# Second mixture: tickets that carry the scores' difference, results scaled where they leave, and a last norm over whole rows with four buffers

### What does this kernel compute?

```python
    def _L1_ffn_ref(x, rw1, rb1, rw2, rb2, ew1, eb1, ew2, eb2):
        ...
        logits = jax.nn.relu(x @ rw1 + rb1) @ rw2 + rb2
        vals, ids = jax.lax.top_k(logits, K)            # K = 2
        probs = jax.nn.softmax(vals, axis=-1)
        ids_f = ids.reshape(N * K)
        probs_f = probs.reshape(N * K)
        xr = jnp.repeat(x.reshape(N, Cx), K, axis=0)
        m = jax.nn.one_hot(ids_f, E, dtype=jnp.int32)
        pos = jnp.cumsum(m, axis=0) - 1
        pos_tok = jnp.take_along_axis(pos, ids_f[:, None], axis=1)[:, 0]
        keep = (pos_tok < CAP).astype(x.dtype)          # CAP = 512
        pos_c = jnp.clip(pos_tok, 0, CAP - 1)
        disp = jnp.zeros((E, CAP, Cx), x.dtype).at[ids_f, pos_c].add(xr * keep[:, None])
        h = jax.nn.relu(jnp.einsum('enc,ech->enh', disp, ew1) + eb1[:, None, :])
        eo = jnp.einsum('enh,ehc->enc', h, ew2) + eb2[:, None, :]
        y = eo[ids_f, pos_c] * (probs_f * keep)[:, None]
        return y.reshape(Bx, Tx, K, Cx).sum(axis=2)
    ...
    x = _layernorm(x + _L1_ffn_ref(x, ...), axis=-1)
    return x
```

### What was edited?

A ticket becomes two words: the number and the difference between the score of this pick and that of the other one. `assign` writes both, for each pick, in place of one copy. `second_in` has rows of 8 bytes. `capped_experts` takes the sigmoid of that difference as the share, and ScalarE multiplies each of the four 128x128 tiles by its column of shares as it copies the result out of PSUM. The shares' computation from `router.lead` is removed. `last_norm` adds the two returned rows to the token's row in two operations over 128x512, without factors, and works with four buffers of everything (LANES = 4) where it had two.

```diff
@@ -127,7 +127,7 @@
     rows_loaded, rows_cleared, n = core.sem("rows_loaded"), core.sem("rows_cleared"), len(ROW_NAMES) * D
     nobody_ready, emptied = core.sem("nobody_ready"), core.sem("emptied")
     with ExitStack() as st:
-        nobody = core.sb("nobody", [P, max(t.shape[0] for t in tickets) // P], I32, st)
+        nobody = core.sb("nobody", [P, max(t.shape[0] * t.shape[1] for t in tickets) // P], I32, st)
         rest = [core.sb(f"row_rest{i}", [1, n], F32, st) for i in range(3)]
         term = [core.sb(f"row_term{i}", [1, n], BF16, st) for i in range(3)]
         with nc.Block() as block:
@@ -139,7 +139,7 @@
                 sp.dma_start(core.cols[:, :], dram["cols"]).then_inc(loaded, 16)
                 sp.wait_ge(nobody_ready, 1)
                 for t in tickets:
-                    sp.dma_start(t.rearrange("(p r) d -> p (r d)", p=P), nobody[:, 0:t.shape[0] // P]).then_inc(emptied, 16)
+                    sp.dma_start(t.rearrange("(p r) d -> p (r d)", p=P), nobody[:, 0:t.shape[0] * t.shape[1] // P].bitcast(F32)).then_inc(emptied, 16)
                 sp.wait_ge(rows_cleared, 1)
                 for i in range(3):
                     sp.wait_ge(split, 2 * i + 1)
@@ -1450,7 +1450,7 @@
             self.sent_rows = [[[sb(f"rows{k}{q}{j}", [P, TG, DW]) for j in range(2)] for q in range(2)] for k in range(2)]
         else:
             self.rows = [[sb(f"rows{q}{j}", [P, GC]) for j in range(2)] for q in range(2)]
-            self.ticket = [[sb(f"ticket{q}{j}", [P, 2 * TG], I32) for j in range(2)] for q in range(2)]
+            self.ticket = [[sb(f"ticket{q}{j}", [P, 2, TG, 2]) for j in range(2)] for q in range(2)]
         self.rT = [sb(f"rT{j}", [P, GC]) for j in range(2)]
         self.high = [sb(f"high{j}", [P, 2, TG]) for j in range(2)]
         self.hit = [sb(f"hit{j}", [P, TG, E]) for j in range(2)]
@@ -1673,7 +1673,10 @@
                     dve.tensor_copy(self.sent_rows[k][q][j][:, :, D].bitcast(I32),
                                     self.numbers[:, bass.ds(g, 1), k * TG:(k + 1) * TG].rearrange("p g t -> p (g t)"))
             else:
-                dve.tensor_copy(self.ticket[q][j][:, :], self.numbers[:, bass.ds(g, 1), :].rearrange("p g c -> p (g c)"))
+                for k in range(2):
+                    dve.tensor_copy(self.ticket[q][j][:, k, :, 0].bitcast(I32),
+                                    self.numbers[:, bass.ds(g, 1), k * TG:(k + 1) * TG].rearrange("p g t -> p (g t)"))
+                    dve.tensor_tensor(self.ticket[q][j][:, k, :, 1], self.high[j][:, k, :], self.high[j][:, 1 - k, :], ALU.subtract)
             dve.tensor_scalar(self.index[q][j][:, :, :], place, float(E * self.region), None, ALU.add).then_inc(self.placed, 1)
 
     def send(self, pool, g, q, j, array, picks=(0, 1)):
@@ -1687,7 +1690,7 @@
         bounds = dict(bounds_check=E * self.region - 1, oob_is_err=False)
         for k in picks:
             for t in range(TG):
-                what = self.sent_rows[k][q][j][:, t, :] if self.carry else self.ticket[q][j][:, k * TG + t:k * TG + t + 1]
+                what = self.sent_rows[k][q][j][:, t, :] if self.carry else self.ticket[q][j][:, k, t, :]
                 pool.indirect_dma_start(array, bass.IndirectOffsetOnAxis(ap=self.index[q][j][:, k, t:t + 1].bitcast(U32), axis=0),
                                         what, None, **bounds).then_inc(self.sent[q][j], 16)
 
...
@@ -2476,7 +2474,7 @@
                 bodies(dve, body)
 
 
-def capped_experts(core, name, router, plan, second_in, row_table, returned):
+def capped_experts(core, name, second_in, row_table, returned):
 
 
 
@@ -2495,9 +2493,9 @@
         b1 = [sb(f"b1{j}", [P, HB]) for j in range(2)]
         b2 = [sb(f"b2{j}", [1, D]) for j in range(2)]
         y = [sb(f"y{j}", [P, GC]) for j in range(2)]
-        e2, total, keep = sb("e2", [P, NG, TG]), sb("total", [P, NG, TG]), sb("keep", [P, NG, 2, TG])
-        ids, ids_f, second = sb("ids", [P, E, TG], I32), sb("ids_f", [P, E, TG]), sb("second", [P, E, TG])
-        rows_f = sb("rows_f", [P, E, TG])
+        listing, share = sb("listing", [P, E, TG, 2]), sb("share", [P, E, TG])
+        share_of = [sb(f"share_of{j}", [P, TG]) for j in range(2)]
+        ids_f, second, rows_f = sb("ids_f", [P, E, TG]), sb("second", [P, E, TG]), sb("rows_f", [P, E, TG])
         row_of = [sb(f"row_of{j}", [P, TG], I32) for j in range(2)]
         back_to = [sb(f"back_to{j}", [P, TG], I32) for j in range(2)]
         ids_loaded, ids_ready, listed, fetching = sem("ids_loaded"), sem("ids_ready"), sem("listed"), sem("fetching")
@@ -2507,7 +2505,7 @@
         x_turned, x_copied, hidden_done = sem("x_turned"), sem("x_copied"), sem("hidden_done")
         h_act, h_dve, out_done, y_ready = sem("h_act"), sem("h_dve"), sem("out_done"), sem("y_ready")
         stored = [sem(f"stored{j}") for j in range(2)]
-        e_ready, step = sem("e_ready"), sem("step")
+        share_ready, shared = sem("share_ready"), sem("shared")
 
         def pairs(eng, body):
             body(0)
@@ -2530,7 +2528,8 @@
                                          (b2[j][:, :], dram["g_eb2"][:, bass.ds(out_col, D)])):
                             sp.dma_start(dst, src).then_inc(w_loaded[j], 16)
 
-                sp.dma_start(ids[:, :, :], second_in.rearrange("(e p t) d -> p e (t d)", p=P, t=TG)).then_inc(ids_loaded, 16)
+                sp.dma_start(listing[:, :, :, :].rearrange("p e t c -> p e (t c)"),
+                             second_in.rearrange("(e p t) c -> p e (t c)", p=P, t=TG)).then_inc(ids_loaded, 16)
                 pairs(sp, body)
 
             @block.gpsimd
@@ -2613,9 +2612,14 @@
                         act.wait_ge(out_done, e + 1)
                         if again(G):
                             act.wait_ge(stored[j], 16 * TG * G)
-                        act.activation(y[j][:, :], bank(j, 1), ACT.Copy).then_inc(y_ready, 1)
-
-                act.activation(e2[:, :, :], router.lead[:, :, :], ACT.Exp).then_inc(e_ready, 1)
+                        act.wait_ge(shared, e + 1)
+                        for t in range(TG):
+                            at = slice(t * D, (t + 1) * D)
+                            i = act.activation(y[j][:, at], bank(j, 1)[:, at], ACT.Copy, scale=share_of[j][:, t:t + 1])
+                        i.then_inc(y_ready, 1)
+
+                act.wait_ge(ids_loaded, 16)
+                act.activation(share[:, :, :], listing[:, :, :, 1], ACT.Sigmoid).then_inc(share_ready, 1)
                 pairs(act, body)
 
             @block.vector
@@ -2629,6 +2633,7 @@
                         if again(G):
                             dve.wait_ge(stored[j], 16 * TG * G)
                         dve.tensor_copy(back_to[j][:, :], ids_f[:, bass.ds(e, 1), :].rearrange("p e t -> p (e t)"))
+                        dve.tensor_copy(share_of[j][:, :], share[:, bass.ds(e, 1), :].rearrange("p e t -> p (e t)")).then_inc(shared, 1)
                         dve.wait_ge(w_loaded[j], 64 * (G + 1))
                         for k in range(2, HB):
                             dve.wait_ge(hidden_done, HB * (2 * G + j) + k + 1)
@@ -2642,7 +2647,7 @@
                     i = dve.memset(xs[j][:, :], 0.0)
                 i.then_inc(blank, 1)
                 dve.wait_ge(ids_loaded, 16)
-                dve.tensor_copy(ids_f[:, :, :], ids[:, :, :]).then_inc(ids_ready, 1)
+                dve.tensor_copy(ids_f[:, :, :], listing[:, :, :, 0].bitcast(I32)).then_inc(ids_ready, 1)
                 dve.wait_ge(ids_ready, 1)
                 dve.tensor_scalar(second[:, :, :], ids_f[:, :, :], float(B * S), float(B * S), ALU.is_ge, ALU.mult)\
                    .then_inc(ids_ready, 1)
@@ -2651,60 +2656,53 @@
                 dve.wait_ge(ids_ready, 3)
                 for j in range(2):
                     row_list(j, j)
-                place = router.place[:, :, :]
-                dve.tensor_scalar(keep[:, :, :, :].rearrange("p g k t -> p g (k t)"), place, 0.0, None, ALU.is_lt)
-                dve.wait_ge(e_ready, 1)
-                dve.tensor_scalar(total[:, :, :], e2[:, :, :], 1.0, None, ALU.add).then_inc(step, 1)
-                dve.wait_ge(step, 1)
-                dve.reciprocal(total[:, :, :], total[:, :, :]).then_inc(step, 1)
-                dve.wait_ge(step, 2)
-                dve.tensor_tensor(e2[:, :, :], e2[:, :, :], total[:, :, :], ALU.mult).then_inc(step, 1)
-                dve.tensor_tensor(plan["share"][:, :, 0, :], total[:, :, :], keep[:, :, 0, :], ALU.mult)
-                dve.wait_ge(step, 3)
-                dve.tensor_tensor(plan["share"][:, :, 1, :], e2[:, :, :], keep[:, :, 1, :], ALU.mult)
+                dve.wait_ge(share_ready, 1)
                 body(0)
                 with dve.Fori(1, E // 2 - 1) as G:
                     body(G)
                 body(E // 2 - 1, last=True)
 
 
-def last_norm(core, name, plan, returned, out):
+def last_norm(core, name, returned, out):
 
     nc = core.nc
     st = ExitStack()
```

(77 more changed lines are left out.)

### What did one profiled run look like?

How to read it: one execution, slowest core, us unless ns; L and a number is a source line. 1 busy time by engine, 2 the same in 40 slices (tenths; PEclk the granted TensorE clock), 3 DMA queues, 4 the chain that set the end, 5 groups by cost and what they waited for, 6 DMA issues and landing times. The chain is left out here.

```text
span 2300.1 us, 45113 instructions
## 1 busy us (share of the span) xinstructions
PE 1831.1 (80%) x15381; PEld 1364.0 (59%) x15381; DVE 1256.0 (55%) x3994; ACT 982.1 (43%) x1719; POOL 604.7 (26%) x652
## 2 busy tenths in 40 slices
PE   5999998799999699598833999999577588871930
PEld 3676776477777477476622999999544344431720
DVE  4666665466666589456642333333389445541137
ACT  2454554356556244355521222222277365551213
POOL 0000000000000011027772333333212036564732
PEclk9999999899999899788856999999888698985975
DMA  3111110211111111001113666666321143301235
GB/s 135 35 36 35 34 36 11 67 36 43 50 36 29 46 63 62 33 33 60 52 46 119 191 190 191 190 194 189 115 57 53 45 122 90 91 21 33 80 95 151
DMA packets 157282, 183.57 MB, mean 80 GB/s; under 512 B 59897, under 2 KB 90213, under 8 KB 156922
## 3 DMA queue, kind: packets, MB, share of 16 engines
q1 hardware_dynamic: 140028, 157.87, 23.6%
q0 software_dynamic: 14848, 20.19, 2.7%
q10 hardware_dynamic: 2304, 4.20, 0.5%
HBM read 112.70 MB, written 37.98 MB: 66 GB/s over the span
## 5 line engine op out<-in xcount | busy, mean ns | idle before, releaser
L2077 POOL DMA_INDIRECT first_out<-gated_y,gated_xs x144 | 139.8, 971 | 282.3 <-DVE gated_y L2181 258.2
L2170 DVE TENSOR_TENSOR gated_hT<-psum,gated_gate 128x512 f32<-128x512 f32 x144 | 99.7, 692 | 207.8 <-PE psum L2113 207.8
L1691 POOL DMA_INDIRECT second_in<-second_ticket,second_index x128 | 125.4, 980 | 103.4 <-DVE second_index L1677 63.2
L2113 PE MATMUL psum<-gated_xT,gated_wg 128*128 128x256 f32 x576 | 149.9, 383 | 1.5 <-DMA gated_wu<-in_e_wu 1.5
L2113 PE MATMUL psum<-gated_xT,gated_wu 128*128 128x256 f32 x576 | 148.7, 381 | 0.0
L2125 PEld LDWEIGHTS psum<-gated_wd,gated_hT 128*128 128x128 f32 x1152 | 139.9, 192 | 4.9 <-DVE gated_hT L2170 1.3
L1691 POOL DMA_INDIRECT first_in<-first_rows,first_index x128 | 126.0, 984 | 62.0 <-issue 37.9
L2125 PE MATMUL psum<-gated_wd,gated_hT 128*128 128x128 f32 x1152 | 140.3, 275 | 0.9 <-DVE gated_hT L2170 0.9
L2155 ACT ACTIVATE gated_gate<-psum 128x512 f32<-128x512 f32 x144 | 86.0, 597 | 124.8 <-PE psum L2113 124.8
L2113 PEld LDWEIGHTS psum<-gated_xT,gated_wu 128*128 128x128 f32 x576 | 110.2, 191 | 15.3
L259 POOL TENSOR_TENSOR rotary_norm_rstd<-rotary_norm_var,half 128x4 f32<-128x4 f32 x16 | 16.2, 1010 | 386.4 <-DVE rotary_norm_var L214 386.4
(11 more groups left out here) (419 smaller groups left out, 4458.6 us busy)
## 6 DMA issues: line engine op xcount, KB each, us to landing
gated_wg<-in_e_wg SPq DMA_DIRECT2D x72, 256.0 KB, 3.1
gated_wu<-in_e_wu SPq DMA_DIRECT2D x72, 256.0 KB, 3.5
gated_wd<-in_e_wd SPq DMA_DIRECT2D x72, 256.0 KB, 2.8
gated_xs<-first_in SPq DMA_DIRECT2D x72, 130.0 KB, 2.4
recurrence_picks_rows<-first_out SPq DMA_DIRECT2D x16, 512.0 KB, 4.0
returned<-context_zeros SPq DMA_DIRECT2D x16, 512.0 KB
last_rows<-returned SPq DMA_DIRECT2D x16, 512.0 KB, 4.3
strided_cT<-in_ctx_last SPq DMA_DIRECT2D x16, 320.0 KB, 3.3
```

The lines of the kernel that those rows point to most:

```text
L1691: pool.indirect_dma_start(array, bass.IndirectOffsetOnAxis(ap=self.index[q][j][:, k, t:t + 1].bitcast(U32), axis=0), what, None, **bounds) ...
L2077: pool.indirect_dma_start(returned, bass.IndirectOffsetOnAxis(ap=xs[u][:, t, D:D + 1].bitcast(U32), axis=0), y[u % 2][:, t, :], None, boun ...
L2113: r = pe.matmul(bank[:, k * BLOCK:(k + 1) * BLOCK], w[:, col:col + P], xT[u % 2][:, :], start=True, stop=True, skip_group_check=True)
L2170: dve.tensor_tensor(hT[u % 2][:, 2 * m:2 * m + 2, :].rearrange("p k q -> p (k q)"), up_bank(m), gate[m][:, :], ALU.mult).then_inc(h_ready, 1)
```

### What were the times without the change?

| quantity | value |
|---|---|
| time, median of 3 runs | 2306.05 us (2304.6 to 2309.8) |
| time of the profiled execution | 2301.89 us |
| its span | 2300.1 us |
| PE busy | 1831.1 us (80%) |
| DVE busy | 1256.0 us (55%) |
| ACT busy | 982.1 us (43%) |
| POOL busy | 604.7 us (26%) |
| last attention with the router, about | 1840 to 2100 us |
| capped experts, about | 2100 to 2218 us |
| last norm | 2218 to 2300 us |

### What was predicted before the run?

It took VectorE to bound the last norm and TensorE, waiting for the index, the router. Its terms, -19.4 + 3.8 + 1.0 + 0.3, about -14 to -15 us, gave 2291.5 us, range 2285 to 2299.

### Faster or slower?

Faster: a run takes 0.74% less time than it did.

The changed kernel took 2289.05 us as the median of 4 runs (2286.03 to 2291.22), beside 2305.32 us (2303.26 to 2309.8) for the kernel before in the same series. The ratio is 0.9926, with a 95% interval of 0.9906 to 0.9946: 16 to 17 us faster. The profiled execution has a span of 2285.8 us, 14.3 us less than that of before.

What follows compares the result with a forecast made beforehand.

Steps and rivals of the forecast that it cites:

- The last norm, forecast at 19.4 us less: Last norm: two 128x512 adds replace eight multiply-adds, 3.3 us a group, 16 times 1.21 us, so 19.4 us less.
- the factor and a gap: Last norm, each group on VectorE: the factor, 0.18 us, and a gap behind it go too.
- Four buffers: room enough, as forecast: Last norm: a group moves 768 KB by DMA in 3.3 us, for which four buffers leave enough room.
- The strongest way to a slower kernel: Last norm at the loads' pace, 5 us a group, router wait up 1 us a pair: 2322 us; chance of slower 0.04.
- The forecast's rate of 233 GB/s: Last norm: DMA rate for 768 KB a group in 3.3 us.
- The router, forecast at 3.8 us more: Router: three more small VectorE operations per group before the index, charged eight times with the last one: 3.8 us more.
- the second group of a pair is placed 0.5 us later: Router: one added operation takes 0.17 us and they overlap by half, delaying the pair's second group 0.5 us.
- The last result's copy, forecast at 1.0 us more: End of the experts: one 0.60 us copy out of PSUM becomes four scaled copies at 0.41 us, 1.0 us more.
- Between the experts, forecast at 0.3 us: Between experts: the transposes mostly cover the longer copy out of PSUM, leaving 0.3 us more.
- The sum of what is given back: Router, last result's copy and between experts together: 3.8 + 1.0 + 0.3 us more.

### Why was the prediction right, and where its terms were off?

The main cause of the gain is the last norm: VectorE, which sets its pace, needs 3.24 us for a group where it needed 4.52 us, and the stage fell from 81.9 to 61.5 us. With each group's two wide adds cut back to eight multiply-adds of 128x128, and nothing else of the change undone, the kernel took 2306.51 us, the time of the kernel before, since the rest of the gain, the missing copy of the factor and fewer turns of the loop, then only pays for what the router and the experts lose. Forecast were 2291.5 us; measured were 2289.05 us.

- **The last norm, forecast at 19.4 us less: 20.4 us.** The forecast took the durations of the same adds elsewhere in the kernel (692 ns) and of the multiply-adds (1.15 us for four), and they came out as such, the wide adds at 691 and 692 ns. It expected 3.3 us a group and got 3.24 us, 1.28 us less than before where it had 1.21 us. Two ends that it left out make the rest: the first add begins 0.3 us sooner after the first load's issue, and the last group is 0.9 us shorter. The gain has four parts, told apart by kernels in between and by their periods: 0.51 us of a group from plain adds in place of multiply-adds with a factor from SBUF (348 ns against 286 ns for one of 128x128), 0.41 us from 128x512 in place of 128x128, 0.22 us from the factor's copy and the gaps at it, and 0.13 us from the loop's turns. The last part is a term that the forecast did not have. With four groups in a turn the loop turns three times instead of seven, and a turn stopped VectorE for 0.48 us in the kernel before (4.80 us from group to group for 4.32 us); the forecast gave the factor and a gap 0.3 us instead, so that the sum came near.
- **The width beside the Trainium skill.** The Trainium skill, page "VectorE: DVE Perf Modes", section "The TRN2 errata — SBUF-src ops pay a fixed extra latency per instruction", says that many small tiles pay that latency each where a single large one pays it once, and gives (N+151)/0.96 ns for an fp32 `tensor_tensor`, 691 ns at 512 elements. This case's trace agrees, with 691 to 692 ns. At 128 elements the formula makes 291 ns, an estimate; the trace has 286 ns. Eight of these in place of two wide adds would be 0.95 us a group, an estimate from the same formula, and more than two thirds of the 1.28 us. The runs show 0.41 us, since in a row four narrow plain adds take 0.91 us where the wide one takes 0.70 us.
- **Four buffers: room enough, as forecast, and worth 3.0 us.** The strongest way to a slower kernel was that loads queued four deep would land late. They did not: the median landing fell from 4.3 to 3.7 us, the first took 3.98 us, and VectorE waited for a load once. (The forecast's rate of 233 GB/s counts 768 KB as 768,000 bytes; with 1024 bytes it is 238 GB/s. Measured over the stage were 205 GB/s.) With two buffers and all else changed, the last norm took 64.5 us for 61.5 us, and VectorE stood still for 4.4 us at the loop's seven turns, where the normalising activations were the last thing to end. With four buffers it stood still for 1.4 us at three turns, with nothing to wait for. Whether two buffers are too few for the chain of one group over VectorE, GpSimd and ScalarE, or only turn the loop more often, stays open; the turns alone could make most of the 3.0 us.
- **The router, forecast at 3.8 us more: 3.2 us, with the wrong mechanism.** The step that failed is "the second group of a pair is placed 0.5 us later", charged eight times. TensorE waits for the first group of the pair, whose index is delayed by about 0.2 us, and it does so in seven pairs: its waits grew from 17.5 to 19.1 us. With the differences, and so the shares, left out of the tickets they were 17.5 us and the stretch between the first and the last send 2.0 us shorter; with eight operations more per group they were 23.4 us and the stretch 5.9 us longer. The other 1.6 us of the 3.2 us go with matmuls that took longer at a lower granted clock (25.26 us at 0.89 of full speed for 24.05 us at 0.94, for 186 of them); the same code varied by 1.6 us from kernel to kernel, and why the clock was granted so is open.
- **The last result's copy, forecast at 1.0 us more: 0.54 us.** The forecast charged each of the four copies 0.41 us, the price of ScalarE's normalising activations, which read SBUF and add a bias; the four copies from PSUM took 1.14 us together where one of 128x512 had taken 0.60 us.
- **Between the experts, forecast at 0.3 us: 1.3 us.** The forecast let the transposes of the next expert's rows on TensorE cover the longer copy. All eight take 1.09 us on TensorE, and the copy 1.15 us, with the transposed rows' copies queued behind it on ScalarE. TensorE began 0.43 us later in each of three pairs. With one copy per result, without the shares, the stage took 110.8 us for 112.7 us.
- **The sum of what is given back** was forecast at 5.1 us and was 5.0 us, because 0.6 us too much in the router and 0.5 us too much at the last result stood against 1.0 us too little between the experts. That the total came so near is in part luck.

### What carries over to other kernels?

Where a vector engine sets the pace of a stage, moving a multiplication to an engine with time to spare pays twice: the operation that is left is cheaper per instruction, and it can span the whole row since it needs no factor per tile. Count the turns of a loop too: each stopped VectorE here for about 0.5 us, so four groups in a turn instead of two saved 1.9 us of 82 us, and a run with fewer buffers that also turns more often does not show what the buffers are worth by themselves. An operation added ahead of a hand-over is priced by who waits for it first, here the first group of a pair, and effects of 1 to 3 us are read from the length of a stage and its waits, since whole spans differed by more than that before the changed code was reached.

### What did the runs show of the hardware that was not expected?

A multiply-add with its factor from a column in SBUF takes 348 ns over 128x128 where a plain add takes 286 ns. Back to back the steps are 0.26 us ((1.14 - 0.348) / 3) and 0.21 us ((0.91 - 0.286) / 3). Whether the factor's column or the second arithmetic step costs it was not tried.

GpSimd's power over 128x4, off the critical path but for the last group, took 1008 ns on the mean before, and 1361 ns beside the wide adds, 1.50 us in most groups:

```profile
2260.45 0.69 DVE L2734 TENSOR_TENSOR last_total<-last_rows,X 128x512 f32<-128x512 f32 x1
2260.50 1.50 POOL L259 TENSOR_TENSOR last_norm_rstd<-last_norm_var,half 128x4 f32<-128x4 f32 x1 [1.39 <-DVE last_norm_var L214]
```

Where the power began before the add, at the loop's three turns and in the last group, which has no add behind it, it took 1.01 us. Beside eight narrow plain adds its mean was 1062 ns, beside narrow multiply-adds 1017 ns. The Trainium skill, page "SBUF — State Buffer", section "Who interferes with whom", says that a VectorE instruction with two SBUF inputs contends with a GpSimd instruction that reads SBUF. The trace agrees that it lengthens, by 0.5 us beside a wide add of 0.69 us; it lengthened far less beside the narrow ones, which have two SBUF inputs as well.
